# Reading the transposed rows position by position in the q and k products of a token tower

## The edit

The moving operand of the q and k products is read position by position: for each of 128 positions the four sequences, which are 129 fp32 elements apart, and then the next position. The PSUM tile, the fp32 leftovers in `rows` and the three bf16 parts then all lie in the same order, position and then sequence. ScalarE's copies and VectorE's subtractions read and write their tiles in the order in which they lie. The number of instructions, what each computes, and the transfers stay as they were.

```diff
--- before.py
+++ after.py
@@ -135,10 +135,14 @@
 
         def part(k, e):
 
-            return parts3[:, k, e * TOK:(e + 1) * TOK].rearrange("p (l b) -> p b l", b=GB)
-
-        def by_seq(tile):
-            return tile.rearrange("p (b l) -> p b l", b=GB)
+            return parts3[:, k, e * TOK:(e + 1) * TOK].rearrange("p (l b) -> p l b", b=GB)
+
+        def token_major(e):
+            return rows[:, e * TOK:(e + 1) * TOK].rearrange("p (l b) -> p l b", b=GB)
+
+        def product():
+
+            return ps[6][:, :].rearrange("p (l b) -> p l b", b=GB)
 
         ot3 = ot[:, :].rearrange("p (n c) -> p n c", c=VW)
         ot4 = ot[:, :].rearrange("p (b h c) -> p b h c", b=GB, c=VW)
@@ -532,11 +536,11 @@
                 act.wait_ge(full_e, n_embed(g, use) + 1)
                 if not isinstance(n_out, int) or n_out > 0:
                     act.wait_ge(out_done[e], n_out)
-                copy(part(0, e), by_seq(ps[6][:, :])).then_inc(part0, 1)
+                copy(part(0, e), product()).then_inc(part0, 1)
 
             def second_part(g, e, use):
                 act.wait_ge(empty_e, n_embed(g, use) + 1)
-                copy(part(1, e), by_seq(rows[:, e * TOK:(e + 1) * TOK])).then_inc(part1, 1)
+                copy(part(1, e), token_major(e)).then_inc(part1, 1)
 
             def q_out_(g, par, e):
                 first_part(g, e, f"q{e}", k_out, 16 * g)
@@ -702,12 +706,12 @@
                 dve.wait_ge(part0, 4 * g + 2 * n + e + 1)
                 if n:
                     dve.wait_ge(part2, 4 * g + e + 1)
-                vec.tensor_tensor(by_seq(rows[:, e * TOK:(e + 1) * TOK]), by_seq(ps[6][:, :]), part(0, e),
+                vec.tensor_tensor(token_major(e), product(), part(0, e),
                                   ALU.subtract).then_inc(empty_e, 1)
 
             def last_part(g, e, n):
                 dve.wait_ge(part1, 4 * g + 2 * n + e + 1)
-                vec.tensor_tensor(part(2, e), by_seq(rows[:, e * TOK:(e + 1) * TOK]), part(1, e),
+                vec.tensor_tensor(part(2, e), token_major(e), part(1, e),
                                   ALU.subtract).then_inc(part2, 1)
 
             def q_out_(g, par, e):
@@ -845,7 +849,7 @@
 
             def project(g, w, e, use):
                 pe.wait_ge(empty_e, n_embed(g, use))
-                tile_product(ps[6], w, e, lambda c: nT[:, c * GB:(c + 1) * GB, 1:S + 1]).then_inc(full_e, 1)
+                tile_product(ps[6], w, e, lambda c: nT[:, c * GB:(c + 1) * GB, 1:S + 1].rearrange("p b s -> p s b")).then_inc(full_e, 1)
 
             def q(g, par, e):
                 project(g, w_q, e, f"q{e}")
```

## The program it belongs to

```python
h = _L0_tok_ref(x, mask, word_emb, pos_emb, type_emb, gamma, beta)      # gather, sum, layer norm
h = h + _L0_attn_ref(_layernorm(h), Wq, Wk, Wv, Eq, Ek, Ev)
h = h + _L0_ffn_ref(_layernorm(h), W_r, W_k, W_v, mu_r, mu_k)

def _L0_attn_ref(x, Wq, Wk, Wv, Eq, Ek, Ev):
    ...
    q, k, v = (proj(Wq), proj(Wk), proj(Wv))                 # (B, H, S, 16) each
    content = einsum('bhld,bhmd->bhlm', q, k)
    rel_k = einsum('bhld,lmd->bhlm', q, Ek[rel])
    rel_q = einsum('bhmd,lmd->bhlm', k, Eq[rel])
    attn = softmax((content + rel_k + rel_q + pos_pos) * scale)
    out = einsum('bhlm,bhmd->bhld', attn, v) + einsum('bhlm,lmd->bhld', attn, Ev[rel])
```

## Baseline

| | before |
|---|---|
| time, median of 3 | 3061.89 us |
| profiled execution, its own time | 3060.09 us |
| span of the profile | 3058.3 us |
| TensorE matmul busy | 2324.4 us (76%) |
| TensorE weight loads busy | 1864.8 us (61%) |
| VectorE busy | 1819.3 us (59%) |
| ScalarE busy | 1638.5 us (54%) |
| GpSimd busy | 1196.5 us (39%) |
| mean granted TensorE clock | 0.886 of full |

### Profiler output for the unedited kernel

One profiled execution on the slowest core, in us unless ns is written; L12 is line 12 of the kernel. 1 busy time (PEld: TensorE's weight loads), 2 busy tenths in 40 slices (PEclk: granted clock), 3 DMA queues, 4 the chain that ended last, 5 costly groups with the idle time before them and its releaser, 6 DMA issues.

```text
span 3058.3 us, 78240 instructions
## 1 busy us (share of the span) xinstructions
PE 2324.4 (76%) x29954; PEld 1864.8 (61%) x29954; DVE 1819.3 (59%) x6459; ACT 1638.5 (54%) x2465; POOL 1196.5 (39%) x1035
## 2 busy tenths in 40 slices
PE   1677787877788777888777878777877777878784
PEld 0566665666666666666666666666666666666663
DVE  2466556666556666566666557666557665567652
ACT  1555565555555555565555555545556555656552
POOL 3344334334334344344343344343344343344321
PEclk9788899888989888898888989888999888998997
DMA  2323443223443224433224443234432244432231
GB/s 73 80 65 93 98 98 87 55 60 93 98 98 79 56 65 96 98 94 82 54 65 98 98 95 68 59 73 97 99 87 63 53 93 98 98 84 63 60 81 35
DMA packets 243108, 243.76 MB, mean 80 GB/s; under 512 B 154362, under 2 KB 222122, under 8 KB 230314
## 3 DMA queue, kind: packets, MB, share of 16 engines
q1 hardware_dynamic: 236586, 221.70, 30.3%
q0 software_dynamic: 6144, 16.79, 2.5%
HBM read 137.66 MB, written 100.68 MB: 78 GB/s over the span
## 4 chain that ended last, share of the span: by engine, by line
PE 43%; DVE 20%; issue 17%; DMA 8%; ACT 6%; POOL 4%; DVEq 0%; POOLq 0%; SPq 0%; ACTq 0%
PE ps L817 12%; PE ps L829 12%; PE ps L933 6%; DMA orel<-o_dram 6%; DVE rows L671 5%; PE ps L893 4%; PE ps L915 3%; PE ps L836 3%; ACT parts L520 3%; DVE rq L742 3%; DVE xrk L781 3%; POOL rq L497 2%; DVE h L760 2%; DVE mrows L671 2%; DMA o_dram<-xrk 2%
## 5 line engine op out<-in xcount | busy, mean ns | idle before, releaser
L497 POOL TENSOR_TENSOR rq<-rq,mx 128x512 f32<-128x512 f32 x512 | 558.9, 1097 | 767.0 <-DVE mx L742 764.9
L520 ACT ACTIVATE rk<-ps 128x512 f32<-128x512 f32 x1024 | 611.9, 640 | 180.5 <-PE ps L817 99.0
L893 PE MATMUL ps<-ks,qs 96*128 96x128 bf16 x2048 | 522.4, 286 | 78.3 <-DVE rq L729 54.7
L742 DVE CUSTOM_DVE_ANT_0 rq<-ps,rq 128x128 f32<-128x128 f32 x2048 | 467.6, 285 | 145.2 <-PE ps L817 135.0
L817 PE MATMUL ps<-ident,rk 128*128 128x128 f32 x2048 | 532.7, 309 | 0.0
L729 DVE COPY rq<-ps 128x512 f32<-128x512 f32 x288 | 189.0, 685 | 348.7 <-PE ps L879 348.2
L572 ACT ACTIVATE rq<-rq 128x1024 f32<-128x1024 f32 x256 | 274.6, 1073 | 226.7 <-POOL rq L497 226.7
L817 PEld LDWEIGHTS ps<-ident,rk 128*128 128x128 f32 x2048 | 321.4, 157 | 105.2 <-issue 59.6
L893 PEld LDWEIGHTS ps<-ks,qs 96*128 96x128 bf16 x2048 | 244.7, 120 | 143.4 <-DVE rq L729 64.8
L817 PE MATMUL ps<-ident,rq 128*128 128x128 f32 x2048 | 305.8, 275 | 25.1 <-ACT rk L520 21.9
L879 PE MATMUL ps<-ks,eqw 99*128 99x64 bf16 x4096 | 251.6, 212 | 73.8 <-DVE rq L729 69.6
(11 more groups left out here) (80 smaller groups left out, 4219.5 us busy)
## 6 DMA issues: line engine op xcount, KB each, us to landing
o_dram<-xrk SPq DMA_DIRECT2D x128, 256.0 KB, 3.4
q_dram<-parts SPq DMA_DIRECT2D x64, 384.0 KB, 2.6
qs<-q_dram SPq DMA_DIRECT2D x64, 384.0 KB, 5.2
k_dram<-parts SPq DMA_DIRECT2D x64, 384.0 KB, 4.7
ks<-k_dram SPq DMA_DIRECT2D x64, 384.0 KB, 5.0
qs<-q_dram SPq DMA_DIRECT2D x64, 256.0 KB, 6.2
ks<-k_dram SPq DMA_DIRECT2D x64, 256.0 KB, 7.4
orel<-o_dram SPq DMA_DIRECT2D x32, 512.0 KB
```

Source lines behind the costliest of these rows:

```text
L497: gps.tensor_tensor(part, part, mx[:, GB * u:GB * (u + 1)].unsqueeze(2).broadcast_to([P, GB, S]), ALU.subtract).then_inc(centred, 1)
L520: return nc.scalar.activation(dst, src, ACT.Copy)
L742: ins = vec.tensor_tensor_reduce(out=rq3[:, n, :], in0=ps[bank][:, b * S:(b + 1) * S], in1=rq3[:, n, :], scale=1.0, scalar=LOWEST, op0=ALU ...
L893: mm(dst, qs4[par][0:KR, u, :, b], ks4[par][0:KR, u, :, b], start=True, stop=False)
```

## A guess before measuring

TensorE was taken as the limit where the next group's q and k products are made, busy 30.66 of 33 us. Shorter waits gave 32 us and the new read cost nothing: 3062 - 32 = 3030 us, range 2985 to 3120.

## Measured

The edit cost 4.9% of the run time.

The changed kernel took 3213.25 us, the median of four runs (3201.18 to 3214.36), beside 3060.96 us for the kernel before: a ratio of 1.0489, 95% interval 1.0459 to 1.0519, 152 us slower by the medians.

What follows compares the result with a forecast made beforehand.

Steps and rivals of the forecast that it cites:

- I expect no cost: q and k products on TensorE: reading columns 516 bytes apart adds nothing, each record of 512 columns staying about 0.43 us.
- the value products of the attention: TensorE evidence for a free read: 128 columns in about 27 ns, 2.4 jumps a nanosecond against 1.2 needed; no proof.
- The way to the other side: q and k products: lone elements at half speed, 1.7 to 3.4 us each, 220 us more, about 3250 us; slower 0.29.
- the gain of the copies: TensorE's waits in the q and k stretch: shorter copies remove 30 to 35 us in all, 32 in the sum.
- The lengths of ScalarE's two copies into the bf16 parts: ScalarE's copies into the parts: from 1354 and 1356 ns to about 600, 6.0 us for each of 32 groups.
- VectorE's last subtraction: VectorE, q and k split: from 1482 ns to about 700, 3.1 us for each of the 32 groups.
- TensorE's for the leftover subtraction: TensorE's wait behind ScalarE's first copy: 36.6 us in the whole run, most of it removed by the shorter copy.
- the waits for work queued behind the slow copies: TensorE's waits for copies queued behind slow ones: some removed, no size of their own, within 30 to 35 us in all.

## Afterwards

### Why the prediction was wrong

The prediction was 3030 us (2985 to 3120) with 0.58 on faster; the time was 3213.25 us.

**The main cause.** TensorE reads the fp32 moving operand of the q and k products at half the pace when each element that it takes is the only one from its block of 16 bytes. The record of 512 columns went from 0.43 to 0.87 us at a granted clock of 1.00, and the four products of a group from 7.82 to 14.77 us: 222 us in 32 groups by this group, 218 us by the busy times of the whole run, on the engine that was already the limit in that stretch (30.66 of 33 us busy). With this read alone put into the kernel before, it took 3271.25 us beside 3081.91, 6.2% more; with it alone taken out of the changed kernel, 3012.06 us, 2.3% less than the same 3081.91. That it is the block, and neither the distance of the jump nor the lack of a neighbour, was seen with other read patterns in place of these: elements 16 bytes apart took 1079 ns a record and elements 512 bytes apart 1049; pairs of neighbours took 620 ns inside a block and 1080 across its boundary. By the Trainium skill (Advanced Engine Details and Errata, SBUF Cachelines) SBUF has lines of 16 bytes, and at least two hits on a line are needed to hide the latency; the traces agree, with 612 ns for a record of elements 8 bytes apart and 1079 for elements 16 bytes apart. A figure of the Trainium skill (SBUF — State Buffer, SBUF: two separate sides) lets fp32 stride up to 4 elements for free; the 1079 ns at a step of 4 elements are against it, and the measurement decides: a step of 2 elements is nearly free here (612 ns, where a read in a run takes 592), one of 4 is not.

**The step that failed: "I expect no cost" for TensorE's read of lone elements.** It was argued from the value products of the attention, 32 records of 128 columns in 1.11 us, which read pairs and jump after each: 64 jumps in 27 ns, 2.4 a nanosecond, twice what the new read would need. This was one rate made out of four. The kernel places those products in four column groups of the array, each with a moving operand of its own. A record of as many fp32 columns that has the whole array takes about (0.60 - 0.27) / 3 = 0.11 us, by this row of the timeline of the kernel before (a quarter of the 0.43 us for 512 columns is the same), so that four were under way at once:

```profile
1513.70 0.60 PE L817 MATMUL ps<-ident,rq 128*128 128x128 f32 x4
```

For one of the four streams it is 64 jumps in 0.11 us, 0.6 a nanosecond. The new read needed 1.2 at full pace, and the slowed products make 512 jumps in 0.87 us, 0.6 a nanosecond. Read so, the row that was taken for reassurance shows only that half of the needed rate is reached; that this half is also the most that one stream gets could not be read from it, and came out in the changed kernel. That the four have separate reads is inferred from these paces and was not measured by itself. The prediction did say that the row was no proof and that each jump there fed two neighbours; it still gave slower only 0.29, and the row could not carry that.

**The way to the other side was named, with its size.** The prediction's case of lone elements read at half speed put 220 us on TensorE; the traces have 218 to 222. It gave 3250 us where 3213 came, and the difference is the gain of the copies, below.

**The gain of the copies was put at half its size.** The lengths of ScalarE's two copies into the bf16 parts were right: they fell from 1354 and 1356 to 597 and 620 ns, where about 600 was said. VectorE's last subtraction fell from 1482 to a mean of 954, where 700 was said: its median is 694, but 63 of the 128 take 1.1 to 1.4 us. Each of these overlaps a GpSimd instruction in the trace, while 61 of the 65 short ones overlap none. The larger miss is what TensorE feels of this. The prediction sized one wait, TensorE's for the leftover subtraction, 36.6 us; the waits for work queued behind the slow copies were named and given no size of their own, and the whole was put at 32 us. With the new order of the copies and subtractions alone the kernel was 70 us faster. Beside the first wait, which fell to 7.5 us, two more shrank, TensorE's for ScalarE's copy of the value products (41.4 to 22.3 us) and for the exponential (35.4 to 8.5). The exponential was seen right behind a bf16 copy in ScalarE's list, and the table of waits had both under other tiles' names. The three together fell by 75 us but TensorE's idle time by 44.9, so which waits make the 70 us is known only in part. With the slow reads in place as well, the copies' gain is smaller: 3271.25 us are a ratio of 1.0623 and the changed kernel 1.0489, 1.3% or some 40 us.

**What the time is made of.** 152 us are some 220 us of slower products, less about 70 us that the shorter copies and subtractions give back. Counted the other way round it is 189 us for the read beside the long copies, less some 40 us for shortening these afterwards: the two halves of the change do not simply add. The first count agrees with the account of TensorE in the profile: 211.4 us more busy, 57.5 us less idle, a span longer by 153.9.

### What to carry to other kernels

When a reorder moves from the output of a copy to the moving operand of TensorE, count how many elements of each 16-byte block are taken before the next block is reached: fp32 read two by two from one block, even with steps, is nearly free, and lone or straddling elements cost double. A rate that is taken from matmuls placed side by side in column groups is a sum of several streams, and has to be divided before it bounds one. When an engine off the path gets shorter instructions, look at every wait of the limiting engine for any tile of that engine, not only for the tiles that the change touches. Here the tile could be written in the order in which TensorE is to read it, which might keep the gain of the copies; it was not tried, and what such a write costs was not measured.

### What the runs showed of the hardware

- Blocks of 16 bytes on TensorE's fp32 moving reads: the median record of 512 columns took 592 to 620 ns with two or more elements taken from a block, 1049 to 1080 with one, 845 and 716 for mixtures of 384 and 320 blocks, whether the jump is 16 or 512 bytes. Where a pair lies in its block matters as much as that it is a pair: 620 ns inside, 1080 across a boundary.
- A bf16 write with a step of 8 bytes costs ScalarE more than twice the time of one in a run (1354 to 597 ns out of PSUM, 1356 to 620 out of SBUF). VectorE's last subtraction, which also reads a bf16 part, went from a median of 1338 to 694 ns. A bf16 read with that step cost VectorE nothing in the leftover subtraction, which reads the first part so and writes fp32 in a run: 692 ns in either order.
- In the changed kernel the last subtraction, which reads two SBUF tiles, took 691 to 694 ns in 65 of 128 cases, 61 of them with no GpSimd instruction beside it, and 1.1 to 1.4 us in the other 63, all beside one. That GpSimd is the cause was not tested.
